# Cross attention of sixteen heads: value products in eleven bursts per head instead of eight, and the turn of the maxima ahead of a burst

## The chip, the cores and the metric

The kernel runs on one core of one Trainium2 chip. The metric is the device time of one execution in microseconds (us). TensorE (PE in the rows) does the matrix products, ScalarE (ACT) the exponentials and copies, VectorE (DVE) the reductions, GpSimd (POOL) large additions, and SyncE (SP) issues the DMAs.

## What is computed

One Perceiver layer: cross attention of 512 queries over 8192 context rows, a linear attention, and a mixture of experts. Only the cross attention matters here (16 heads of 32 columns, float32):

```python
q = layernorm(x) @ Wq + bq          # 512 x 512
k = ctx @ Wk + bk                   # 8192 x 512
v = ctx @ Wv + bv
scores = einsum('bhqd,bhkd->bhqk', q, k) / sqrt(32)
attn = softmax(scores, axis=-1)     # over 8192 keys
out = einsum('bhqk,bhkd->bhqd', attn, v)
```

## The kernel before

`project_context` projects the context, `attend` runs the sixteen heads, `finish` does the rest. The change lies in `attend` alone.

A head has 64 key tiles of 128 keys; 4 tiles are a **quad**, so a head has 16 quads. In `attend` each step k from 0 to 63 of a head h does two products on TensorE, one behind the other:

- `scores` (L621): the scores of key tile k of head h, 128 keys by 512 queries, with high and low parts stacked (97 rows). ScalarE makes the exponentials of it (L761) into `prob`, a ring of 32 tiles.
- `unit` (L600): scores of a later head in the other layout, 128 queries by 512 keys, 64 of them per head, running 8 ahead: steps 0 to 55 do units 8 to 63 of head h+1, steps 56 to 63 units 0 to 7 of head h+2. VectorE reduces each to a maximum (L693), and after unit 63 all 64 to one (`mx`, L697).

Both kinds have three PSUM banks each: a score product waits until the exponential of three tiles ago is done, a unit until the reduction of three units ago is done.

Between steps TensorE does **bursts**. `values` (L635) multiplies `prob` with the values of whole quads, 4 tiles side by side in column groups of 32; each product is two passes in the trace. In the code before, a burst is always one octet (two quads): seven in head h at steps 11, 19, 27, ..., 59, and the last octet of head h-1 at step 3 of head h. The denominators (sums of exponentials) are split by `OWNER`: quads marked B are added up by GpSimd (L729 the first two of a head, L732 each further one), quads marked P go through TensorE inside the burst (L644). `denominators` (L652) puts the sum of GpSimd into `den_ps` for head h-1; `DEN_AT = 1` places it after octet 1, at step 19.

The **turn**: after the maxima of head h+1 are complete, `turn` (L607) multiplies `mx` with the identity, so that the maxima lie in one row, in the first row of a PSUM bank of the units; ScalarE copies it, negated, into `q2` (`copy_turn`, L765). It stands behind unit 1 of head h+2 (step 57), and unit 2 waits for the copy because it uses the bank. ScalarE also copies the output of head h-1 (`values_out`, L769) and its denominators (`denominators_out`, L775).

Every engine runs its list in order. Heads 0 and 1 and heads 14 and 15 are written out; heads 2 to 13 are a loop of six passes, two heads each, so there are five jumps back. In head 15 no units are left; `LAST_OWNER` is its split, and the free unit banks double the score banks.

Of the kernel before, what the change touches and what calls it, by code (L numbers as in the profile page):

```python
# [18 lines left out]
ACT = mybir.ActivationFunctionType  # L19
# [8 lines left out]
H = 16  # L28
HD = D // H
KB = 512  # L30
BLOCKS = KEYS // KB
KT = KEYS // P
# [2 lines left out]
QUADS = KT // 4  # L35
SLOTS = 32
AHEAD = 8
OCTETS = QUADS // 2
DEN_AT = 1
UNITS = C * (KEYS // 512)  # L40
PARTS = UNITS + 1
BANKS = 3
# [1 line left out]

OWNER = "BBBBPBBPBBPBBPBP"
LAST_OWNER = "BBBBPPBPPBPPBPPP"


class Chain:
# [411 lines left out]
def owners(h):  # L463

    return LAST_OWNER if isinstance(h, int) and h == H - 1 else OWNER

# [5 lines left out]
def pe_quads(own):  # L472
    return [q for q in range(QUADS) if own[q] == "P"]
# [7 lines left out]
def attend(nc, scratch, ident, ones, stacks, maxima, o_part, den_d):  # L481
# [10 lines left out]
    with ExitStack() as ctx:  # L492
# [85 lines left out]
        def units_beside(q):  # L578

            return [(1 + (4 * q + j + AHEAD) // UNITS, (4 * q + j + AHEAD) % UNITS) for j in range(4)]  # L580
# [5 lines left out]
        @block.tensor  # L586
        def _(pe):
            def unit(i, u, h, base, n):

                c, t = n // C, n % C  # L590
                per = UNITS // LOADS
                if n % per == 0 and not first_pair(i):
                    pe.wait_ge(keys_in[u][n // per], 48 * i)
                if n == 0:
                    pe.wait_ge(q1_in[u], 48 * i)
                freed = n - free_at(u, n)
                pe.wait_ge(part_done, base + freed - (freed <= 0))
                if n == 2:
                    pe.wait_ge(turn_copied, h)
                pe.matmul(pass1[bank_of(u, n)][:, :], q1[0:KS, u, t * P:(t + 1) * P],  # L600
                          keys[0:KS, u, c * 512:(c + 1) * 512], start=True, stop=True).then_inc(p1_ready, 1)

            def turn(u, h):

                pe.wait_ge(part_done, PARTS * (h + 1))
                for t in range(C):
                    m = pe.matmul(pass1[bank_of(1 - u, 2)][0:1, t * P:(t + 1) * P], mx[:, t:t + 1], ident[:, :], start=True, stop=True)  # L607
                m.then_inc(turned, 1)

            def scores(i, u, h, base, k, first):  # L610
                if is_last(h):
                    ago = 2 if k < 2 else 5
                    if not 2 <= k < 5:
                        pe.wait_ge(exp_done, base + k - ago)
                elif not (first and u == 0 and k < BANKS):
                    pe.wait_ge(exp_done, base + k - free_at(u, k))
                if k == 0:
                    if not first:
                        pe.wait_ge(q2_in[u], 48 * i)
                    pe.wait_ge(turn_copied, h + 1)  # L620
                pe.matmul(score_bank(u, h, k)[:, :], keys[0:KM, u, k * P:(k + 1) * P], q2[0:KM, u, :],  # L621
                          start=True, stop=True).then_inc(score_ready, 1)

            def values(i, u, h, o, first):

                own = owners(h)
                if o == 0:
                    pe.wait_ge(v_in[u], 16 * (i + 1))
                    if not first:
                        pe.wait_ge(o_evac, h)  # L630
                if is_last(h):
                    pe.wait_ge(exp_done, KT * h + 8 * (o + 1))
                for q in (2 * o, 2 * o + 1):
                    for j in range(4):
                        m = pe.matmul(out_ps[j * HD:(j + 1) * HD, :], vh[:, u, 4 * q + j, :], prob[:, (4 * q + j) % SLOTS, :],  # L635
                                      start=q == 0, stop=q == QUADS - 1)
                    m.then_inc(pv_done, 1)
                for q in (2 * o, 2 * o + 1):
                    if q not in pe_quads(own):
                        continue  # L640
                    if q == pe_quads(own)[0] and not first:
                        pe.wait_ge(den_evac, h)
                    for j in range(4):
                        m = pe.matmul(den_ps[j * HD:(j + 1) * HD, :], ones[:, 0:HD], prob[:, (4 * q + j) % SLOTS, :],  # L644
                                      start=q == pe_quads(own)[0], stop=False)
                    m.then_inc(den_fed, 1)

            def denominators(u, h):
                own = owners(h)
                pe.wait_ge(pool_added, pool_adds(OWNER) * h + pool_adds(own))  # L650
                for j in range(4):
                    m = pe.matmul(den_ps[j * HD:(j + 1) * HD, :], ones[:, 0:HD], pool_sum[:, u, j * S:(j + 1) * S], start=False, stop=True)  # L652
                m.then_inc(den_done, 1)

            def pair(i, first, last):
                for u in range(2):
                    h = 2 * i + u
                    exps, parts_done = KT * h, [PARTS * (h + d) for d in (1, 2)]
                    fresh = first and u == 0
                    before = (i, 0) if u else (i - 1, 1)  # L660
                    for q in range(QUADS):
                        for j, (d, n) in enumerate(units_beside(q)):
                            scores(i, u, h, exps, 4 * q + j, first)
                            if not last or u + d < 2:
                                unit(i + (u + d) // 2, (u + d) % 2, h + d, parts_done[d - 1], n)
                            if n == 1 and not (last and u == 1):
                                turn((u + d - 1) % 2, h + d - 1)
                        o = q // 2 - 1
                        if q % 2 or (o < 0 and fresh):
                            continue  # L670
                        if o < 0:
                            if is_last(h):
                                pe.wait_ge(exp_done, KT * h)
                            values(*before, h - 1, OCTETS - 1, first and u == 1)
                        else:
                            values(i, u, h, o, fresh)
                        if o == DEN_AT and not fresh:
                            denominators(1 - u, h - 1)

            pair(0, True, False)  # L680
            with pe.Fori(1, H // 2 - 1) as i:
                pair(i, False, False)
            pair(H // 2 - 1, False, True)
            values(H // 2 - 1, 1, H - 1, OCTETS - 1, False)
            denominators(1, H - 1)

        @block.vector
# [56 lines left out]

        @block.scalar
        def _(act):
            def exponentials(u, h, q, js, first):
                for j in js:
                    k = 4 * q + j
                    if j == 0:  # L750
                        ago = SLOTS // 4
                        back, at = (0, q - ago) if q >= ago else (1, q - ago + QUADS)
                        if not (first and u == 0 and back):
                            act.wait_ge(pv_done, QUADS * (h - back) + at + 1)
                            own = owners(h - back)
                            if at in pe_quads(own):
                                act.wait_ge(den_fed, len(pe_quads(OWNER)) * (h - back) + pe_quads(own).index(at) + 1)
                            else:
                                act.wait_ge(pool_added, pool_adds(OWNER) * (h - back) + max(pool_adds(own, at), 1))
                    act.wait_ge(score_ready, KT * h + k + 1)  # L760
                    act.activation(prob[:, k % SLOTS, :], score_bank(u, h, k)[:, :], ACT.Exp, scale=1.0 / math.sqrt(HD)).then_inc(exp_done, 1)  # L761

            def copy_turn(u, h):
                act.wait_ge(turned, h + 1)
# [12 lines left out]
            def pair(i, first, last):  # L777
                for u in range(2):
                    h = 2 * i + u
                    for q in range(QUADS):  # L780
                        exponentials(u, h, q, (0, 1), first)
                        d, n = units_beside(q)[1]
                        if n == 1 and not (last and u == 1):
                            copy_turn((u + d - 1) % 2, h + d - 1)
                        exponentials(u, h, q, (2, 3), first)
                        if q == 1 and not (first and u == 0):
                            values_out(h - 1)
                        if q == 2 * DEN_AT + 3 and not (first and u == 0):
                            denominators_out((u + 1) % 2, h - 1, first)

            pair(0, True, False)
# [669 lines left out]
```

## Time and profile before

| | |
|---|---|
| runs | 1576.8, 1578.98, 1578.98 us; median 1578.98 us |
| profiled execution | 1577.08 us, of it span 1575.4 us |
| busy in the span | PE 1496.5, DVE 864.9, POOL 810.2, ACT 722.2 us |
| heads of attention | from about 410 to 1320 us of the span |

The busy time of TensorE is modelled: a product counts as busy from its start until its modelled end, and products overlap. For this kernel the distance between the starts of two rows says more than the busy share. Start to start of two products is 0.23 to 0.24 us where nothing holds them.

### The profile page before, as it was taken

The page shows a single profiled execution, that of the slowest core. Times are in us where ns is not written, and L with a number is a line of the kernel's source. Part 1 is how long each engine was busy: PE and PEld are TensorE (multiplying, and loading weights), DVE is VectorE, ACT ScalarE, POOL GpSimd, SP SyncE. Part 2 cuts the span into 40 slices and gives each one's busy share as a digit, 9 for nine tenths or more (in the row PEclk, how much of TensorE's full clock was granted, in tenths as well). Part 3 has the DMA queues.
Part 4 walks back from the last instruction along what each step waited for, and adds up shares of the span by engine and source line. Part 5 has one row for each costly group of instructions (what it writes and reads, how often), then busy time and mean ns, then how long its engine had stood idle before and what let it go on. Part 6 is the DMA issues. An engine that isn't in the chain of part 4 may idle for free. (4 is left out here: it accounts for less than half of the span.)

```text
span 1575.4 us, 24461 instructions
## 1 busy us (share of the span) xinstructions
PE 1496.5 (95%) x7828; PEld 909.9 (58%) x7828; DVE 864.9 (55%) x1355; ACT 722.2 (46%) x1292; POOL 810.2 (51%) x206
## 2 busy tenths in 40 slices
PE   8999999999999999999999999999999986889899
PEld 6678888888544444444444444444444432567677
DVE  4343343333777667676767666676676701445442
ACT  4222222222466665565655565665565673441210
POOL 5000000000479779779778778877877974231242
PEclk9999999999999999999999999999999998889999
DMA  8277666765432332322323323223224003120020
GB/s 272 86 232 226 192 189 201 224 188 153 159 92 67 88 83 66 97 72 65 97 72 78 85 72 84 79 74 89 72 73 93 23 1 117 48 81 28 20 87 28
DMA packets 90682, 163.68 MB, mean 104 GB/s; under 512 B 8625, under 2 KB 41649, under 8 KB 83186
## 3 DMA queue, kind: packets, MB, share of 16 engines
q1 hardware_dynamic: 90610, 162.86, 35.9%
q8 instruction: 29, 0.48, 0.1%
q14 instruction: 43, 0.35, 0.1%
HBM read 102.14 MB, written 53.61 MB: 99 GB/s over the span
## 5 line engine op out<-in xcount | busy, mean ns | idle before, releaser
L693 DVE TENSOR_REDUCE parts<-pass 128x1 f32<-128x512 f32 x952 | 583.9, 683 | 268.1 <-PE pass L600 267.5
L732 POOL TENSOR_TENSOR pool_sum<-prob,pool_sum 128x2048 f32<-128x2048 f32 x140 | 641.2, 4580 | 59.3 <-ACT prob L761 49.3
L761 ACT ACTIVATE prob<-score 128x512 f32<-128x512 f32 x992 | 517.1, 614 | 333.6 <-PE score L621 321.2
L621 PE MATMUL score<-q,keys 97*128 97x512 f32 x992 | 410.9, 418 | 10.8 <-ACT prob L761 9.7
L600 PE MATMUL pass<-keys,q 96*128 96x512 f32 x952 | 411.3, 432 | 7.2 <-ACT q L765 4.7
L729 POOL TENSOR_TENSOR pool_sum<-prob 128x2048 f32<-128x2048 f32 x16 | 73.3, 4579 | 515.2 <-ACT prob L761 515.2
L621 PEld LDWEIGHTS score<-q,keys 97*128 97x128 f32 x992 | 188.4, 190 | 152.9 <-issue 109.3
L600 PEld LDWEIGHTS pass<-keys,q 96*128 96x128 f32 x952 | 180.2, 189 | 135.0 <-DVE parts L693 112.6
L635 PE MATMUL out_ps<-prob,vh 128*32 128x512 f32 x2048 | 249.1, 604 | 5.4 <-ACT prob L761 4.4
L249 ACT ACTIVATE khi<-proj,bk_sb 128x512 fp32r<-128x512 f32 x64 | 43.9, 690 | 223.0 <-PE proj L385 211.0
L635 PEld LDWEIGHTS out_ps<-prob,vh 128*32 128x32 f32 x2048 | 53.9, 110 | 118.5 <-issue 111.8
L945 POOL TENSOR_TENSOR w_low<-w_raw,w_high 128x2048 fp32r<-128x2048 f32 x13 | 59.6, 4586 | 113.6 <-ACT w_high L1141 113.6
L317 DVE SCALAR_TENSOR_TENSOR klo<-proj,bk_sb,khi 128x512 fp32r<-128x512 f32 x64 | 47.8, 750 | 123.8 <-ACT khi L249 123.8
L385 PE MATMUL proj<-chi,whi 128*128 128x512 f32 x256 | 101.7, 397 | 6.7 <-DVE clo L297 6.7
L385 PE MATMUL proj<-clo,whi 128*128 128x512 f32 x256 | 101.6, 397 | 0.0
L385 PE MATMUL proj<-chi,wlo 128*128 128x512 f32 x256 | 101.6, 397 | 0.0
L398 PE MATMUL proj<-whi,chi 128*128 128x512 f32 x256 | 100.0, 390 | 0.4 <-ACT o_part L256 0.4
L398 PE MATMUL proj<-whi,clo 128*128 128x512 f32 x256 | 99.8, 390 | 0.0
L398 PE MATMUL proj<-wlo,chi 128*128 128x512 f32 x256 | 99.8, 390 | 0.0
L644 PE MATMUL den_ps<-prob,ones 128*32 128x512 f32 x672 | 87.8, 598 | 0.0
L327 DVE COPY o_part<-proj 128x512 f32<-128x512 f32 x32 | 22.0, 692 | 85.9 <-PE proj L398 85.9
L385 PEld LDWEIGHTS proj<-chi,whi 128*128 128x128 f32 x256 | 49.0, 191 | 17.6 <-DVE clo L297 6.7
(192 smaller groups left out, 1325.5 us busy)
## 6 DMA issues: line engine op xcount, KB each, us to landing
keys<-keys_high SPq DMA_DIRECT2D x112, 256.0 KB, 4.6
keys_high<-khi SPq DMA_DIRECT2D x16, 1024.0 KB, 4.4
keys_low<-klo SPq DMA_DIRECT2D x16, 1024.0 KB, 7.8
values<-o_part SPq DMA_DIRECT2D x16, 1024.0 KB, 9.1
vh<-values SPq DMA_DIRECT2D x16, 1024.0 KB, 4.8
o_part<-in_ctxT SPq DMA_DIRECT2D x15, 1024.0 KB, 11.1
keys<-keys_low SPq DMA_DIRECT2D x56, 256.0 KB, 4.2
w_raw<-in_experts SPq DMA_DIRECT2D x8, 1024.0 KB, 5.2
```

What stands on the lines that cost most here:

```text
L317: dve.scalar_tensor_tensor(klo[:, u, g, :], bank[g][:, :], bk[:, g:g + 1], khi[:, u, g, :].bitcast(F32), ALU.add, ALU.subtract).then_inc(k ...
L385: m = pe.matmul(bank[g][:, :], w[:, 0, c, g * P:(g + 1) * P], x[:, u, c, :], start=c == 0 and n == 0, stop=c == C - 1 and n == 2)
L398: m = pe.matmul(bank[4 + t % 2][:, :], x[:, u, c, t * P:(t + 1) * P], w[:, 1, c, :], start=c == 0 and n == 0, stop=c == C - 1 and n == 2)
L600: pe.matmul(pass1[bank_of(u, n)][:, :], q1[0:KS, u, t * P:(t + 1) * P], keys[0:KS, u, c * 512:(c + 1) * 512], start=True, stop=True).then_ ...
L621: pe.matmul(score_bank(u, h, k)[:, :], keys[0:KM, u, k * P:(k + 1) * P], q2[0:KM, u, :], start=True, stop=True).then_inc(score_ready, 1)
L635: m = pe.matmul(out_ps[j * HD:(j + 1) * HD, :], vh[:, u, 4 * q + j, :], prob[:, (4 * q + j) % SLOTS, :], start=q == 0, stop=q == QUADS - 1)
L644: m = pe.matmul(den_ps[j * HD:(j + 1) * HD, :], ones[:, 0:HD], prob[:, (4 * q + j) % SLOTS, :], start=q == pe_quads(own)[0], stop=False)
L693: dve.tensor_reduce(parts[:, n % C, n // C:n // C + 1], pass1[bank_of(u, n)][:, :], AX.X, ALU.max).then_inc(part_done, 1)
L729: pool.tensor_tensor(pool_sum[:, u, :], four(quads[0]), four(q), ALU.add).then_inc(pool_added, 1)
L732: pool.tensor_tensor(pool_sum[:, u, :], four(q), pool_sum[:, u, :], ALU.add).then_inc(pool_added, 1)
L761: act.activation(prob[:, k % SLOTS, :], score_bank(u, h, k)[:, :], ACT.Exp, scale=1.0 / math.sqrt(HD)).then_inc(exp_done, 1)
L945: pool.tensor_tensor(wlo[:, w % 2], raw[:, w % RING], whi[:, w % 2].bitcast(F32), ALU.subtract).then_inc(w_lo, 1)
```

## The change

Nine lines of tables and the loops over them. The diff, cut to its core:

```diff
-OCTETS = QUADS // 2
-DEN_AT = 1
+BURSTS = {6: (0,), 12: (1,), 18: (2, 3), 24: (4,), 30: (5, 6), 36: (7,), 42: (8, 9), 48: (10,), 54: (11,), 60: (12, 13)}
+TAIL_AT, TAIL = 2, (14, 15)
+DEN_AT, TURN_AT = 24, 60
...
-OWNER = "BBBBPBBPBBPBBPBP"
-LAST_OWNER = "BBBBPPBPPBPPBPPP"
+OWNER = "BBBBBBBPBBPPBPBP"
+LAST_OWNER = "BBBBBBPPBPPPBPPP"
...
-                if n == 2:
+                if n == 5:
                     pe.wait_ge(turn_copied, h)
...
-            def turn(u, h):
-
-                pe.wait_ge(part_done, PARTS * (h + 1))
+            def turn(u, h, beside):
+
+                pe.wait_ge(part_done, PARTS * (h + 1) + (3 if beside else 0))
...
-            def values(i, u, h, o, first):
+            def values(i, u, h, quads, first):
...
                 if is_last(h):
-                    pe.wait_ge(exp_done, KT * h + 8 * (o + 1))
-                for q in (2 * o, 2 * o + 1):
+                    pe.wait_ge(exp_done, KT * h + 4 * (quads[-1] + 1))
+                for q in quads:
...
+                    for k in range(KT):
+                        d, n = units_beside(k // 4)[k % 4]
+                        scores(i, u, h, exps, k, first)
+                        if not last or u + d < 2:
+                            unit(i + (u + d) // 2, (u + d) % 2, h + d, parts_done[d - 1], n)
+                        if k == TAIL_AT and not fresh:
                             if is_last(h):
                                 pe.wait_ge(exp_done, KT * h)
-                            values(*before, h - 1, OCTETS - 1, first and u == 1)
-                        else:
-                            values(i, u, h, o, fresh)
-                        if o == DEN_AT and not fresh:
+                            values(*before, h - 1, TAIL, first and u == 1)
+                        if k == TURN_AT and not (last and u == 1):
+                            turn(1 - u, h + 1, not last)
+                        if k in BURSTS:
+                            values(i, u, h, BURSTS[k], fresh)
+                        if k == DEN_AT and not fresh:
                             denominators(1 - u, h - 1)
...
+                    for k in range(KT):
+                        if k == TAIL_AT + 1 and not (first and u == 0):
                             values_out(h - 1)
-                        if q == 2 * DEN_AT + 3 and not (first and u == 0):
+                        exponential(u, h, k, first)
+                        if k == TURN_AT and not (last and u == 1):
+                            copy_turn(1 - u, h + 1)
+                        if k == DEN_AT + 3 and not (first and u == 0):
                             denominators_out((u + 1) % 2, h - 1, first)
```

Bursts now stand after every sixth step: quad 0 alone after step 6, quad 1 after 12, quads 2 and 3 after 18, and so on; quads 14 and 15 follow after step 2 of the next head. `OWNER` still has five quads for TensorE and eleven for GpSimd; `LAST_OWNER` has eight and eight where it had nine and seven. The last product of the denominators moves from step 19 to step 24, the turn from step 57 to step 60, where unit 4 has been issued and the turn waits for the reductions of units 0 to 2 as well; unit 5 takes over the wait for the copy. The waits of GpSimd and SyncE are the same in the code; both stand on counts that other engines now reach at other steps.

TensorE around the turn in head 1, whose steps are written out, before. `score` are score products, `pass1x` units, `mx` the turn, `out_ps` a burst's value products, `den_ps` its denominators; `x4` is the number of products:

```order
L621 MATMUL score0<-q2,keys 128x512 [waits exp_done]
L600 MATMUL pass11<-keys,q1 128x512 [waits part_done,q1_in1,keys_in10]
L621 MATMUL score1<-q2,keys 128x512 [waits exp_done]
L600 MATMUL pass12<-keys,q1 128x512 [waits part_done]
L607 MATMUL pass10<-ident,mx 1x128 [waits part_done]
L607 MATMUL pass10<-ident,mx 1x128 x3
L621 MATMUL score2<-q2,keys 128x512 [waits exp_done]
L600 MATMUL pass10<-keys,q1 128x512 [waits turn_copied,part_done]
L621 MATMUL score0<-q2,keys 128x512 [waits exp_done]
L600 MATMUL pass11<-keys,q1 128x512 [waits part_done]
L635 MATMUL out_ps<-prob,vh 32x512 x8
L644 MATMUL den_ps<-prob,ones 32x512 x4
```

And with the change:

```order
L622 MATMUL score2<-q2,keys 128x512 [waits exp_done]
L601 MATMUL pass10<-keys,q1 128x512 [waits part_done]
L622 MATMUL score0<-q2,keys 128x512 [waits exp_done]
L601 MATMUL pass11<-keys,q1 128x512 [waits part_done]
L622 MATMUL score1<-q2,keys 128x512 [waits exp_done]
L601 MATMUL pass12<-keys,q1 128x512 [waits part_done]
L608 MATMUL pass10<-ident,mx 1x128 [waits part_done]
L608 MATMUL pass10<-ident,mx 1x128 x3
L636 MATMUL out_ps<-prob,vh 32x512 x8
L645 MATMUL den_ps<-prob,ones 32x512 x4
L622 MATMUL score2<-q2,keys 128x512 [waits exp_done]
L601 MATMUL pass10<-keys,q1 128x512 [waits turn_copied,part_done]
```

Before, the turn is followed by a score product and by the unit that waits for `turn_copied`; now the burst stands between the turn and that unit, and three more units stand ahead of the turn.

TensorE at the start of head 2 (the first head in the loop; the register rows set up waits), from the score product of key tile 2 on, before:

```order
L621 MATMUL score2<-q2,keys 128x512 [waits exp_done]
L597 REGISTER_ALU
L600 MATMUL pass12<-keys,q1 128x512 [waits part_done]
L616 REGISTER_ALU
L621 MATMUL score0<-q2,keys 128x512 [waits exp_done]
L597 REGISTER_ALU
L600 MATMUL pass10<-keys,q1 128x512 [waits part_done]
L635 MATMUL out_ps<-prob,vh 32x512 x8
L644 MATMUL den_ps<-prob,ones 32x512 x4
```

And with the change:

```order
L622 MATMUL score2<-q2,keys 128x512 [waits exp_done]
L598 REGISTER_ALU
L601 MATMUL pass12<-keys,q1 128x512 [waits part_done]
L636 MATMUL out_ps<-prob,vh 32x512 x8
L645 MATMUL den_ps<-prob,ones 32x512 x4
L617 REGISTER_ALU
L622 MATMUL score0<-q2,keys 128x512 [waits exp_done]
L598 REGISTER_ALU
L601 MATMUL pass10<-keys,q1 128x512 [waits part_done]
```

The burst with the last quads of the head before now comes one score product earlier, ahead of the one (tile 3) that waits for the exponential of tile 0.

## Rows read from the trace of the kernel before

**Rows 1.** Who waited for whom, 500 to 1260 us: total us, times, longest us.

```profile
ACT prob L761 <- PE score L621: 279.8, 126, 5.6
DVE parts L693 <- PE pass L600: 238.8, 123, 5.3
```

**Rows 2.** Timeline of TensorE, one octet: start us, us, engine line op, operands, count.

```profile
759.60 1.92 PE L635 MATMUL out_ps<-prob,vh 128*32 128x512 f32 x16
761.45 0.50 PE L621 MATMUL score<-q,keys 97*128 97x512 f32 x1
...
762.03 0.40 PE L621 MATMUL score<-q,keys 97*128 97x512 f32 x1
...
764.17 0.50 PE L600 MATMUL pass<-keys,q 96*128 96x512 f32 x1
...
765.37 0.50 PE L600 MATMUL pass<-keys,q 96*128 96x512 f32 x1
765.80 1.92 PE L635 MATMUL out_ps<-prob,vh 128*32 128x512 f32 x16
...
768.51 0.50 PE L621 MATMUL score<-q,keys 97*128 97x512 f32 x1
```

**Rows 3.** Timeline of TensorE and VectorE around a turn.

```profile
795.86 0.50 PE L621 MATMUL score<-q,keys 97*128 97x512 f32 x1
...
796.63 2.48 DVE L693 TENSOR_REDUCE parts<-pass 128x1 f32<-128x512 f32 x4 [2.17 <-PE pass L600]
...
799.15 0.22 DVE L697 TENSOR_REDUCE mx<-parts 128x4 f32<-128x64 f32 x1
...
799.60 1.03 PE L607 MATMUL pass<-ident,mx 128*1 128x128 f32 x8
...
800.56 0.51 PE L621 MATMUL score<-q,keys 97*128 97x512 f32 x1
...
801.94 0.40 PE L600 MATMUL pass<-keys,q 96*128 96x512 f32 x1
...
802.27 0.64 PE L635 MATMUL out_ps<-prob,vh 128*32 128x512 f32 x4
```

**Rows 4.** First additions of heads 1, 6, 7 and 14 in the timeline of GpSimd.

```profile
470.87 4.58 POOL L729 TENSOR_TENSOR pool_sum<-prob 128x2048 f32<-128x2048 f32 x1 [7.39 <-ACT prob L761]
...
758.02 4.58 POOL L729 TENSOR_TENSOR pool_sum<-prob 128x2048 f32<-128x2048 f32 x1 [9.09 <-ACT prob L761]
...
814.71 4.58 POOL L729 TENSOR_TENSOR pool_sum<-prob 128x2048 f32<-128x2048 f32 x1 [7.24 <-ACT prob L761]
...
1222.25 4.56 POOL L729 TENSOR_TENSOR pool_sum<-prob 128x2048 f32<-128x2048 f32 x1 [7.31 <-ACT prob L761]
```

**Rows 5.** Timeline of TensorE and ScalarE around a jump back of the loop.

```profile
748.78 0.51 PE L621 MATMUL score<-q,keys 97*128 97x512 f32 x1 [0.21 <-ACT prob L761]
...
750.06 0.39 PE L600 MATMUL pass<-keys,q 96*128 96x512 f32 x1
...
751.24 2.07 ACT L761 ACTIVATE prob<-score 128x512 f32<-128x512 f32 x4 [2.20 <-issue]
...
751.89 0.50 PE L621 MATMUL score<-q,keys 97*128 97x512 f32 x1 [1.44 <-ACT prob L761]
```

**Rows 6.** Stretch from 1100 to 1105 us: us, busy us (instructions) of PE, PEld, DVE, ACT, POOL, PEclk, DMA share, GB/s.

```profile
1100.00:1105.00 5.00, 5.00 (x22) 1.18 (x25) 0.69 (x1) 1.12 (x3) 0.00 (x0) 0.50 0.23 56
```

**Rows 7.** Timeline of TensorE and ScalarE in head 15.

```profile
1273.92 0.50 PE L621 MATMUL pass<-q,keys 97*128 97x512 f32 x1
...
1301.70 0.97 PE L621 MATMUL pass<-q,keys 97*128 97x512 f32 x3
...
1302.32 1.57 ACT L761 ACTIVATE prob<-pass 128x512 f32<-128x512 f32 x3 [1.42 <-PE pass L621]
...
1304.43 1.92 PE L635 MATMUL out_ps<-prob,vh 128*32 128x512 f32 x16 [0.47 <-ACT prob L761]
...
1316.19 1.92 PE L635 MATMUL out_ps<-prob,vh 128*32 128x512 f32 x16 [1.54 <-ACT prob L761]
```

More of the change, by code:

```diff
@@ L622, in scores @@
                           start=True, stop=True).then_inc(score_ready, 1)
-            def values(i, u, h, o, first):
+            def values(i, u, h, quads, first):
                 own = owners(h)
-                if o == 0:
+                if quads[0] == 0:
                     pe.wait_ge(v_in[u], 16 * (i + 1))
@@ L637, in values @@
                     m.then_inc(pv_done, 1)
-                for q in (2 * o, 2 * o + 1):
+                for q in quads:
                     if q not in pe_quads(own):
@@ L660, in pair @@
                     before = (i, 0) if u else (i - 1, 1)
[L661 to L671, printed above, removed]
+                    for k in range(KT):
[4 more added lines that the diff above has]
+                        if k == TAIL_AT and not fresh:
                             if is_last(h):
                                 pe.wait_ge(exp_done, KT * h)
-                            values(*before, h - 1, OCTETS - 1, first and u == 1)
-                        else:
-                            values(i, u, h, o, fresh)
-                        if o == DEN_AT and not fresh:
+                            values(*before, h - 1, TAIL, first and u == 1)
[4 more added lines that the diff above has]
+                        if k == DEN_AT and not fresh:
                             denominators(1 - u, h - 1)
@@ L683, in _ @@
             pair(H // 2 - 1, False, True)
-            values(H // 2 - 1, 1, H - 1, OCTETS - 1, False)
+            values(H // 2 - 1, 1, H - 1, TAIL, False)
             denominators(1, H - 1)
@@ L746, in _, with exponential @@
         def _(act):
[L747 to L761, printed above, removed]
+            def exponential(u, h, k, first):
+                q = k // 4
+                if k % 4 == 0:
+                    ago = SLOTS // 4
+                    back, at = (0, q - ago) if q >= ago else (1, q - ago + QUADS)
+                    if not (first and u == 0 and back):
+                        act.wait_ge(pv_done, QUADS * (h - back) + at + 1)
+                        own = owners(h - back)
+                        if at in pe_quads(own):
+                            act.wait_ge(den_fed, len(pe_quads(OWNER)) * (h - back) + pe_quads(own).index(at) + 1)
+                        else:
+                            act.wait_ge(pool_added, pool_adds(OWNER) * (h - back) + max(pool_adds(own, at), 1))
+                act.wait_ge(score_ready, KT * h + k + 1)
+                act.activation(prob[:, k % SLOTS, :], score_bank(u, h, k)[:, :], ACT.Exp, scale=1.0 / math.sqrt(HD)).then_inc(exp_done, 1)
             def copy_turn(u, h):
@@ L779, in pair @@
                     h = 2 * i + u
[L780 to L786, printed above, removed]
+                    for k in range(KT):
+                        if k == TAIL_AT + 1 and not (first and u == 0):
                             values_out(h - 1)
-                        if q == 2 * DEN_AT + 3 and not (first and u == 0):
+                        exponential(u, h, k, first)
+                        if k == TURN_AT and not (last and u == 1):
+                            copy_turn(1 - u, h + 1)
+                        if k == DEN_AT + 3 and not (first and u == 0):
                             denominators_out((u + 1) % 2, h - 1, first)
```

## The prediction

> **What bounds the kernel now.** I read the list of waits of the attention stage first, then the timeline of TensorE step by step, then the first additions of GpSimd as a clock that ticks once per head. The waits say that ScalarE and VectorE stand idle for TensorE (279.8 and 238.8 us) [rows 1], so TensorE's list sets the pace. What the list loses must be read from start to start. An octet [rows 2]: the eight steps run from 761.45 to 765.80, 4.35 us; the burst from 765.80 to 768.51, 2.71 us with one group of denominators, and 1.85 us without (759.60 to 761.45). The difference, 0.86, is one quad's worth of four products in two passes. So a burst is 0.86 per quad (value quads and denominator quads alike) plus 0.13 for the change over (1.85 less 1.72).
>
> Within the eight steps the first takes 0.58 (761.45 to 762.03), since nothing is in flight behind a burst. The next four take 0.47 each. Unit 5 of the octet starts 2.72 after the first score product (764.17) and is the first in the long form of 0.50 us, a restart after a wait. From there on the steps go at VectorE's pace: four reductions in 2.48 us [rows 3] make 0.61 apart, more than 0.47, and three banks are used up after five units. Two whole steps at this pace lie in each octet. From the last unit to the burst it is 0.43 (765.37 to 765.80), and 0.33 where nothing had held the unit (801.94 to 802.27) [rows 3].
>
> A head adds up: seven sections of 4.34, the one with the turn 6.41 (795.86 to 802.27) [rows 3], 22 quads of 0.86 (16 value, 5 denominator, the last product) and 8 times 0.13: 30.4 + 6.4 + 18.9 + 1.0 = 56.7 us. The first additions of heads 6 and 7 are 814.71 - 758.02 = 56.69 apart [rows 4]. The account closes, so I use it for the new order.
>
> **Part one: bursts after six steps.** The work in quads stays the same, 22 of 0.86. Bursts rise from 8 to 11, so three more change overs: 0.39. Sections become one of four steps (3 to 6), and ten of six. A section of six ends just where the octet's trouble starts: 2.72 to unit 5, then 0.43: 3.15. If unit 5 is not held at all it is 2.47 + 0.23 + 0.33 = 3.03. In the octet unit 5 is held by only 0.02 us, but it already pays the restart, so I take 3.15 and keep 3.03. The section of four is 0.58 + 2 x 0.47 + 0.57 = 2.09. Does VectorE catch up over the shortest burst? Section plus one quad is 3.15 + 0.99 = 4.14; its six reductions begin 0.77 after the section [rows 3] and end at 0.77 + 5 x 0.61 + 0.68 = 4.50, while the next one can't begin before 4.91. It does. ScalarE's exponentials are 0.49 to 0.52 apart, so they are no tighter.
>
> A burst of one quad alone isn't in the trace, and there are two per head. By difference it is 0.99; from above, 1.23, the busy 1.04 of eight products (half of a 1.92 row, with its fill) and 0.19 for the load behind it; from below 0.86. I take 0.99, as the bursts of two and three quads lie on one line. The ends are +0.5 and -0.3 us per head.
>
> **Part two: the turn.** Now the turn waits at step 57 for `mx`, the next score product starts 0.96 later (799.60 to 800.56) and unit 2 waits for the copy [rows 3]. In the new place the section starts with unit 63, whose reduction ends at 0.77 + 0.68 = 1.45; `mx` with its gaps takes 0.30 more; the reductions of units 0 to 2 end at 1.75 + 1.22 + 0.68 = 3.65. Unit 4 would be followed at 3.55, so the turn waits a little and starts at 3.72, and the burst 0.96 later, at 4.68. That is 1.53 over a plain section, where before it is 6.41 - 4.34 = 2.07. The copy of 0.6 us lies under the burst of 2.71 that follows; if that cover were gone, unit 5 would pay it, about 0.8.
>
> Head: 2.09 + 8 x 3.15 + 4.68 + 3.15 (steps 61 to 2) = 35.12, plus 18.92, plus 11 x 0.13 = 1.43: **55.47 us**, 1.2 less than before.
>
> **Part three: the jump back.** At each of the five jumps ScalarE is idle for 2.20 us with nothing to wait for ("issue"), and the score product of tile 3 then waits 1.44 for the exponential of tile 0 [rows 5]. With the tail burst at step 2 this score product comes behind 2.71 us of burst, and exponential 0 is done in that time: 751.24 is 1.2 us behind the last unit (750.06), the burst ends 3 us behind it. What stays is the small wait of score product 0 for the exponential two tiles back (0.21 idle at 748.78, with its restart about 0.4). Between the first additions of head 1 and head 14 lie 1222.25 - 470.87 = 751.4 us [rows 4]. Thirteen heads of 55.47 and five times 0.4 are 723.1. So this part gives 28.3 us. It is more than 13 x 1.2 + 5 x 1.4 = 22.6, because the clock falls: from 1100 to 1105 TensorE has a granted clock of 0.50, the level of 1.2 GHz [rows 6], right behind the fifth jump. The account without falls (13 x 56.7 + 5 x 1.8) is 746, so they cost about 5 us, and they should go with the idle time that stood before them.
>
> The Trainium skill (Runtime: NRT & Kernel Launch, Instruction fetch mechanics) says that a taken branch to a page that is not at hand must be fetched first. ScalarE's 2.20 us at the jump agrees. By this rule the stall is not removed, only covered.
>
> **Part four: first and last heads.** Head 0 has three more bursts and the same shorter sections: 1.2. Head 14 has no units after step 55; its turn still waits for `mx`: 1.1 with the shorter way to the tail. In head 15 TensorE and ScalarE take turns [rows 7]: a burst ends at 1301.70, the first exponential starts 0.62 later, they come 0.49 apart, and the next burst, which needs four of them, starts at 1304.43, 2.73 after. From the end of head 14's tail burst (1273.92) to the last value burst (1316.19) it is 42.27. In the new order a burst needs three exponentials of its section (2.24) or one (then the six score products bind, 1.5). Four sections need three (2.24, or about 1.8 where ScalarE still has one queued: 8.1 together), six are bound by the products (9.2), the first of four steps takes 1.3: 18.6. The bursts in between are 14 value quads, 6 denominator quads and the last product, 21 x 0.86, and ten times 0.13: 19.4. Together 38.0 to 38.1, a gain of 4.2, between 2.5 and 5.5. GpSimd has seven additions there, the last one ready after exponential 51 and done before the end.
>
> **Costs that stay at nothing.** GpSimd: ten additions of 4.65 spacing are 46.5 of 55.5 us. It idles 7 to 9 us before each head's first [rows 4]. The last one (quad 14) ends about when the next head starts, 20 us ahead of the product at step 24 that needs it; ring slots are needed 9 us or more after their quad was added. ScalarE's copy of the denominators follows at step 27, ahead of the first denominator quad (7) at step 36. SyncE queues its store of them in front of the loads of q1 and of keys for head h+3; these start some 3 us later and are wanted from step 56 on, over 20 us later. The copy of the output stands ahead of exponential 3 but lies under the burst, as the denominator products follow the last value product.
>
> **Sum.** 28.3 + 1.2 + 1.1 + 4.2 = 34.8 us. The profiled execution took 1577.08, which gives 1542.3; the median of the runs is 1.9 above it: **1544 us**.
>
> **Rivals.** (a) Sections run free at 3.03: 9 x 0.12 for 15 heads is 16 more, 1528. For it: 0.02 us decide. Against: every octet shows the restart. (b) The jump still costs. If TensorE's own jump stalls too, or the clock still falls, five times 1.8 or the 5 us of falls come back: 1550 to 1555. For it: TensorE jumps as well. Against: it passed its jump with 0.21 idle. By the same page every engine could stall as ScalarE does; the rows of TensorE don't show it. (c) Small prices add up (single quads at 1.23: +7; the turn 0.4 later in each head: +6; head 15 at its low end: +2): 1559. (d) Slower: the clock falls in every head. A fall costs 2 to 3 us; the gain is 2.3 us per head, so one fall per head decides it, and two give 1544 + 15 x 5 = 1619. It would need idle time of TensorE like the 1.44 at the jump; in the new order the longest that I find is some 0.3 ahead of the turn.
>
> The Trainium skill (TensorEngine Tiling (Array Packing), Key Properties) says that a change of tiling mode drains TensorE, which speaks against this change: a head now changes 22 times where it was 16. The rows hold this price already (0.13, and the slow first and last step), and I find no other.
>
> **How the numbers follow.** Forecast 0.62 (1535 to 1550), (a) 0.12, (b) 0.12, (c) 0.10, (d) 0.04. The range 1531 to 1557 leaves out (d), most of (c) and half of (a). About 0.2% is what a measurement can tell here. Only (d) is slower: faster 0.94, same 0.02, slower 0.04.
>
> **What would show it.** First additions 55.5 apart in plain heads and at most 0.5 more over a jump; six steps in 3.0 to 3.2 us, burst of one quad near 1.0; the turn's product 3.7 after its section starts and no wait of unit 5 for the copy; no wait of 1.4 behind a jump and a granted clock of 1.00 from 500 to 1260 us; 38 us from tail to last burst in head 15. Wrong would be: waits of ScalarE for GpSimd's sums, heads over 56 us, or a clock below 1 in plain heads.

## The result

The changed kernel takes 1541.51 us (median of four, 1538.0 to 1543.4) against 1578.38 us before: ratio 0.9761, 95% interval 0.9736 to 0.9786, so 37 us or 2.4% faster. A second measurement on the chip of the last experiments gave 1540.12 and 0.9761. The forecast was 1544 with 1531 to 1557.

The profiled execution took 1543.42 us, its span is 1541.7 us, 33.7 less than before. Where the time went shows first in the additions of GpSimd that open a head (timeline, as [rows 4]), heads 1, 5, 6, 7 and 14:

```profile
473.29 4.59 POOL L727 TENSOR_TENSOR pool_sum<-prob 128x2048 f32<-128x2048 f32 x1 [7.84 <-ACT prob L758]
...
695.24 4.58 POOL L727 TENSOR_TENSOR pool_sum<-prob 128x2048 f32<-128x2048 f32 x1 [8.73 <-ACT prob L758]
...
750.95 4.59 POOL L727 TENSOR_TENSOR pool_sum<-prob 128x2048 f32<-128x2048 f32 x1 [9.17 <-ACT prob L758]
...
806.17 4.58 POOL L727 TENSOR_TENSOR pool_sum<-prob 128x2048 f32<-128x2048 f32 x1 [8.68 <-ACT prob L758]
...
1194.33 4.59 POOL L727 TENSOR_TENSOR pool_sum<-prob 128x2048 f32<-128x2048 f32 x1 [8.91 <-ACT prob L758]
```

A plain head is 806.17 - 750.95 = 55.22 us (56.69 in [rows 4]), a head over a jump 750.95 - 695.24 = 55.71. From head 1 to head 14 it is 721.0 us instead of 751.4: 30.3 of the 33.7.

The timeline of TensorE at the first bursts of a head answers to [rows 2]:

```profile
748.66 1.06 PE L636 MATMUL out_ps<-prob,vh 128*32 128x512 f32 x8
749.66 0.50 PE L622 MATMUL score<-q,keys 97*128 97x512 f32 x1
...
752.38 0.51 PE L601 MATMUL pass<-keys,q 96*128 96x512 f32 x1
752.81 1.06 PE L636 MATMUL out_ps<-prob,vh 128*32 128x512 f32 x8
753.81 0.50 PE L622 MATMUL score<-q,keys 97*128 97x512 f32 x1
```

A section of six takes 3.15 us (749.66 to 752.81) and ends right behind its unit 5, still in the long form with its restart. A burst of one quad takes 1.00 us.

The turn, TensorE and VectorE, answers to [rows 3]:

```profile
733.14 0.50 PE L622 MATMUL score<-q,keys 97*128 97x512 f32 x1
...
734.64 0.22 DVE L695 TENSOR_REDUCE mx<-parts 128x4 f32<-128x64 f32 x1
...
736.84 0.93 PE L608 MATMUL pass<-ident,mx 128*1 128x128 f32 x7
737.50 0.63 PE L636 MATMUL out_ps<-prob,vh 128*32 128x512 f32 x3
737.60 0.27 PE L608 MATMUL pass<-ident,mx 128*1 128x128 f32 x1
...
740.38 0.50 PE L622 MATMUL score<-q,keys 97*128 97x512 f32 x1
740.72 0.39 PE L601 MATMUL pass<-keys,q 96*128 96x512 f32 x1
```

It starts 3.70 us into its section. The burst starts 0.66 behind it, with the last product of the turn among the first value products, and unit 5 (740.72) waits for no copy.

Around a jump back, TensorE and ScalarE, as [rows 5]:

```profile
742.28 0.50 PE L622 MATMUL score<-q,keys 97*128 97x512 f32 x1 [0.22 <-ACT prob L758]
...
743.55 0.40 PE L601 MATMUL pass<-keys,q 96*128 96x512 f32 x1
743.88 1.92 PE L636 MATMUL out_ps<-prob,vh 128*32 128x512 f32 x16
...
744.88 0.60 ACT L758 ACTIVATE prob<-score 128x512 f32<-128x512 f32 x1 [2.39 <-issue]
...
746.59 0.50 PE L622 MATMUL score<-q,keys 97*128 97x512 f32 x1
```

ScalarE still stands 2.39 us, but TensorE is in its burst from 743.88 on and goes on at 746.59 without a wait. In the list of waits of TensorE, 500 to 1200 us, this is all that is left (us in total, times, longest):

```profile
PE score L622 <- ACT prob L758: 1.2, 6, 0.2
PE pass L601 <- DVE parts L691: 0.2, 1, 0.2
```

The stretches before and after the first heads show the clock (columns as in [rows 6]). The first fence is the kernel before, the second the changed one:

```profile
410.00:425.00 15.00, 15.00 (x71) 8.48 (x70) 12.02 (x20) 10.11 (x20) 9.73 (x3) 0.89 0.58 196
500.00:1200.00 700.00, 682.41 (x3774) 333.12 (x3772) 477.46 (x787) 418.63 (x812) 554.56 (x122) 0.99 0.31 79
```

```profile
410.00:425.00 15.00, 15.00 (x56) 8.81 (x59) 11.07 (x18) 10.05 (x19) 6.50 (x2) 0.71 0.42 159
500.00:1200.00 700.00, 696.09 (x3944) 355.94 (x3935) 499.56 (x821) 432.90 (x845) 575.44 (x127) 1.00 0.32 83
```

From 500 to 1200 us the granted clock is 1.00 and no fall is left. At the entry to the heads it is lower than before, 0.71 against 0.89 of full speed over 15 us, which is 15 x 0.18 = 2.7 us of full-speed work lost in this execution. The first score product of the heads, in this execution and in the profile of the second measurement of the same kernel, and the same stretch in that one:

```profile
408.72 0.76 PE L622 MATMUL score<-q,keys 97*128 97x512 f32 x1 [1.06 <-PEq L86]
```

```profile
406.02 0.76 PE L622 MATMUL score<-q,keys 97*128 97x512 f32 x1 [1.06 <-PEq L86]
410.00:425.00 15.00, 14.58 (x73) 8.05 (x71) 11.61 (x19) 9.90 (x20) 10.19 (x3) 0.96 0.43 138
```

The heads start 2.70 us earlier there, behind code that the change doesn't touch, and the first addition of head 1 follows after 63.02 us instead of 64.57. From head 1 to head 14 both take the same (721.07 and 721.04 us). So how long the clock stays low at the entry differs between executions of one kernel, and the 2.7 us can't be put down to the change.

Head 15, TensorE, as [rows 7]:

```profile
1243.56 0.73 PE L622 MATMUL pass<-q,keys 97*128 97x512 f32 x2
...
1248.42 0.50 PE L622 MATMUL score<-q,keys 97*128 97x512 f32 x1
...
1250.94 1.92 PE L636 MATMUL out_ps<-prob,vh 128*32 128x512 f32 x16 [0.85 <-ACT prob L758]
...
1256.25 0.50 PE L622 MATMUL score<-q,keys 97*128 97x512 f32 x1
...
1258.41 1.92 PE L636 MATMUL out_ps<-prob,vh 128*32 128x512 f32 x16 [0.51 <-ACT prob L758]
...
1282.83 1.92 PE L636 MATMUL out_ps<-prob,vh 128*32 128x512 f32 x16 [1.20 <-ACT prob L758]
```

From the tail burst's end to the last value burst it is 39.27 us instead of 42.27.

### The profile page after: what moved, and what is told of

Same layout as the page of the kernel before. It is cut to its first block and busy times, and to the rows that moved or that the text cites. A ratio compares the mean times of both kernels' runs of the same rounds, so it can differ in the third digit from the quotient of the medians.

```text
span 1541.7 us, 24447 instructions
## 1 busy us (share of the span) xinstructions
PE 1479.2 (96%) x7820; PEld 920.2 (60%) x7820; DVE 867.9 (56%) x1355; ACT 720.2 (47%) x1292; POOL 815.3 (53%) x207
## 5 line engine op out<-in xcount | busy, mean ns | idle before, releaser
L601 PE MATMUL pass<-keys,q 96*128 96x512 f32 x952 | 396.8, 417 | 1.5 <-DVE parts L691 0.2
L636 PE MATMUL out_ps<-prob,vh 128*32 128x512 f32 x2048 | 259.6, 602 | 3.2 <-ACT prob L758 3.1
L940 POOL TENSOR_TENSOR w_low<-w_raw,w_high 128x2048 fp32r<-128x2048 f32 x13 | 59.6, 4586 | 113.5 <-ACT w_high L1136 113.5
```

The source lines that it names most:

```text
L940: pool.tensor_tensor(wlo[:, w % 2], raw[:, w % RING], whi[:, w % 2].bitcast(F32), ALU.subtract).then_inc(w_lo, 1)
```

## The experiments

All of them are edits of the changed kernel unless said otherwise. Theory: three causes of about equal size (sections that end before VectorE's pace takes hold, the turn ahead of a burst, ScalarE's jump covered by a burst), and a fourth, small one in head 15. Rivals: one of them alone; or the bursts themselves.

**Octets, with the turn at its new place.** Tail burst at step 4, so the jump isn't covered.

```diff
-BURSTS = {6: (0,), 12: (1,), 18: (2, 3), 24: (4,), 30: (5, 6), 36: (7,), 42: (8, 9), 48: (10,), 54: (11,), 60: (12, 13)}
-TAIL_AT, TAIL = 2, (14, 15)
-DEN_AT, TURN_AT = 24, 60
+BURSTS = {8 * o + 12: (2 * o, 2 * o + 1) for o in range(7)}
+TAIL_AT, TAIL = 4, (14, 15)
+DEN_AT, TURN_AT = 20, 60
```

> Bursts of two quads every eight steps again (steps 12, 20, ..., 60, tail at step 4), but the new place of the turn, step 60 ahead of a burst, and the new table of owners stay. My account: octet sections of 4.35 us come back, the turn's section falls from 6.4 to about 5.6, so 0.8 us per head are won over the kernel before and the wait of 1.4 us at each jump is back: about 1566 us. Rival 'it is the turn that pays': near 1542. Rival 'nothing but the covered jump and the clock pays': near 1578.

Measured: 1565.29 us, ratio 0.9918 (0.9887 to 0.9949). Plain heads are 55.96 us apart, 0.73 less than before. So in octets the new place of the turn gives 0.7 us per head, some 11 us, where the medians show 14, and neither rival fits. The table of owners changed too; it is tried alone below and is worth nothing.

**The tail burst one step later.**

```diff
-TAIL_AT, TAIL = 2, (14, 15)
+TAIL_AT, TAIL = 3, (14, 15)
```

> The changed kernel with the tail burst at step 3 instead of 2, so that the score product that waits for the exponential of tile 0 stands ahead of the burst again. My account: the wait of 1.4 to 1.7 us comes back five times, the section 61 to 3 has seven steps (about 0.1 us more per head beside the shorter one after it), and the clock may fall behind some of the jumps, as before: 1549 to 1556 us, with granted clock below 1.00 behind a jump in some stretch. Rival 'the jump was not covered but gone for another reason': 1541 to 1543.

Measured: 1557.38 us, ratio 0.9867 (0.9823 to 0.9911). Timeline of TensorE at a jump, and the waits of TensorE from 500 to 1200 us:

```profile
746.63 0.39 PE L601 MATMUL pass<-keys,q 96*128 96x512 f32 x1
748.92 0.50 PE L622 MATMUL score<-q,keys 97*128 97x512 f32 x1 [1.90 <-ACT prob L758]
```

```profile
PE score L622 <- ACT prob L758: 9.7, 11, 2.0
```

The wait is back with 1.9 us. At one jump, in the head that is 59.64 us long, the rows behind it show more (timeline of TensorE, then the busy time in stretches, columns as in [rows 6]):

```profile
862.19 0.50 PE L622 MATMUL score<-q,keys 97*128 97x512 f32 x1 [2.02 <-ACT prob L758]
862.84 3.11 PE L636 MATMUL out_ps<-prob,vh 128*32 128x512 f32 x16
```

```profile
860.00:865.00 5.00, 2.98 (x19) 0.95 (x22) 1.84 (x3) 2.06 (x4) 0.00 (x0) 0.84 0.67 162
865.00:870.00 5.00, 5.00 (x31) 1.67 (x24) 1.89 (x3) 2.17 (x4) 0.00 (x0) 0.81 0.53 188
```

Behind a wait of 2.02 us the mean granted clock is 0.84 and 0.81, and a burst of two quads takes 3.11 us instead of 1.92. Plain heads cost only 0.1 more (55.32), heads over a jump 57.5 to 59.6 instead of 55.7. One step of one burst is worth 16 us by the medians (13 by the two profiled executions), a little more than expected.

**The turn back at step 57**, with its old wait.

```diff
-DEN_AT, TURN_AT = 24, 60
+DEN_AT, TURN_AT = 24, 57
-                if n == 5:
+                if n == 2:
...
-                pe.wait_ge(part_done, PARTS * (h + 1) + (3 if beside else 0))
+                pe.wait_ge(part_done, PARTS * (h + 1))
```

> The changed kernel with the turn back at step 57 and the wait for its copy at unit 2, as before the change. My account: the turn waits for mx until about 1.95 us in its section, unit 2 for the copy until 3.7 us, and the burst starts at 5.1 instead of 4.4 us: 0.7 us per head, 1552 us. Rival 'the place of the turn is indifferent, VectorE sets the section anyway': 1542. Rival 'the turn pays most of the 37 us': above 1565.

Measured: 1545.45 us, ratio 0.9798 (0.9763 to 0.9832). Plain heads are 55.76 us apart instead of 55.22, 0.54 more, but heads over a jump only 0.34 more (56.04 for 55.70). From head 1 to head 14 it is 5.5 us, and the medians show 4 to 5. So the place of the turn matters, by less than expected (0.7 per head, 1552 us): the section with the turn takes 4.91 us (731.15 to 736.06), where 5.1 was expected, against 4.36 in the changed kernel (788.79 to 793.15).

**Bursts after every fifth step**, thirteen per head.

```diff
...
+BURSTS = {6: (0,), 10: (1,), 15: (2,), 20: (3,), 25: (4,), 30: (5, 6), 35: (7,), 40: (8,), 45: (9,), 50: (10, 11), 55: (12,), 60: (13,)}
-DEN_AT, TURN_AT = 24, 60
+DEN_AT, TURN_AT = 25, 60
-OWNER = "BBBBBBBPBBPPBPBP"
+OWNER = "BBBBBBBPBPBBPPBP"
```

> Thirteen bursts per head, after every fifth step (6, 10, 15, ..., 60, tail at 2); quads owned by TensorE 7, 9, 12, 13, 15, last denominators at step 25. My account: a section of five steps costs 2.56 us, since unit 5 with its restart does not occur, and a change over 0.13: (2.56 + 0.13) / 5 = 0.538 us per step against (3.14 + 0.13) / 6 = 0.545, and the maxima are complete before the turn's section: 54.4 us per head against 55.2, 1530 us. Rival 'each burst costs more than 0.13, because the short ones drain TensorE': two more bursts per head make it slower, 1545 us or more.

> The thirteen bursts after every fifth step again, now beside the changed kernel: 0.8 us per head in 13 heads and as much in the first, some 12 to 14 us below the changed kernel, 1527 us. If its lead came from the chip or the run, within 4 us of it.

Measured: 1527.06 us, ratio 0.9675 (0.9641 to 0.9709), and in the second run beside the changed kernel 1529.02 us, ratio 0.9684 (0.9659 to 0.9710), 11 us below it, where 12 to 14 were expected. Plain heads are 54.40 us apart; 54.4 was expected. The timeline of TensorE at the turn:

```profile
782.57 0.50 PE L622 MATMUL score<-q,keys 97*128 97x512 f32 x1
...
785.38 0.93 PE L608 MATMUL pass<-ident,mx 128*1 128x128 f32 x7
786.04 0.63 PE L636 MATMUL out_ps<-prob,vh 128*32 128x512 f32 x3
```

The turn stands 2.81 us into its section. Two more bursts per head make the kernel faster, which is against the rival that short bursts are dear. This version beats both kernels.

**Bursts after every fourth step**, fifteen per head.

```diff
...
+BURSTS = {4 * q + 6: (q,) for q in range(14)}
-DEN_AT, TURN_AT = 24, 60
+DEN_AT, TURN_AT = 26, 58
-OWNER = "BBBBBBBPBBPPBPBP"
+OWNER = "BBBBBBBPBPBBPPBP"
```

> Fifteen bursts per head, one quad after every fourth step (6, 10, ..., 58, tail of two quads at 2), turn at step 58. My account: a section of four steps costs 2.09 and a change over 0.13, 0.555 us per step against 0.545 in the changed kernel, but the turn's section is shorter: 55.2 to 55.9 us per head, 1541 to 1550 us. Rival 'change overs are free, only VectorE's pace counts': below 1532. Rival 'a change over costs 0.4 or more in short bursts': 1560 or more.

Measured: 1567.81 us, ratio 0.9927 (0.9903 to 0.9950); plain heads 56.6 us. That is beyond what I had expected, yet the rows price a step as I did:

```profile
756.81 0.50 PE L622 MATMUL score<-q,keys 97*128 97x512 f32 x1
...
758.87 1.06 PE L636 MATMUL out_ps<-prob,vh 128*32 128x512 f32 x8
759.87 0.50 PE L622 MATMUL score<-q,keys 97*128 97x512 f32 x1
...
799.08 0.40 PE L601 MATMUL pass<-keys,q 96*128 96x512 f32 x1
800.68 0.93 PE L608 MATMUL pass<-ident,mx 128*1 128x128 f32 x7 [1.20 <-DVE parts L691]
```

Section 2.06, burst 1.00. Most of the loss is in two places that my plan left: the turn's section is too short for VectorE, and the turn waits 1.20 to 1.6 us; and between step 58 and the tail at step 2 lies a section of eight steps at VectorE's pace. With them the account is 13 x 2.06 + 4.36 (turn) + 4.34 (eight steps) + 18.9 + 15 x 0.13 = 56.3, of the 56.6 measured. So this run doesn't speak for a dearer change over either, though its time lies where that rival had put it.

A smaller part of the loss comes from the clock. Two of its heads over a jump take 58.6 us instead of 56.9, and in both the granted clock falls behind the wait of the turn. One of them, TensorE and then the stretch (columns as in [rows 6]):

```profile
1086.08 1.58 PE L608 MATMUL pass<-ident,mx 128*1 128x128 f32 x7 [1.55 <-DVE parts L691]
1085.00:1090.00 5.00, 3.92 (x24) 2.00 (x24) 1.03 (x2) 0.58 (x1) 0.27 (x1) 0.66 0.01 2
```

This is a wait for VectorE and stands ahead of the loop's jump, so a fall doesn't need the jump.

**The old table of owners.**

```diff
-DEN_AT, TURN_AT = 24, 60
+DEN_AT, TURN_AT = 18, 60
-OWNER = "BBBBBBBPBBPPBPBP"
+OWNER = "BBBBPBBPBBPBBPBP"
```

> The changed kernel with the old table of owners for heads 0 to 14 (quads 4, 7, 10, 13, 15 on TensorE) and the last denominators at step 18, which quad 4 on TensorE asks for. My account: the same work in the same number of bursts, GpSimd with slack in either order: 1541 to 1543 us. Rival 'the new table is needed for GpSimd or for VectorE to keep up over the bursts': 1547 or more.

Measured: 1540.05 us, ratio 0.9754 (0.9711 to 0.9798): no difference that the spread of the runs would show. The table and the place of the last denominators are worth nothing by themselves.

**Maxima over half of the columns**, in the kernel before and in the changed one.

```diff
-                dve.tensor_reduce(parts[:, n % C, n // C:n // C + 1], pass1[bank_of(u, n)][:, :], AX.X, ALU.max).then_inc(part_done, 1)
+                dve.tensor_reduce(parts[:, n % C, n // C:n // C + 1], pass1[bank_of(u, n)][:, 0:256], AX.X, ALU.max).then_inc(part_done, 1)
```

> The kernel before the change, with the maxima taken over half of each unit's 512 columns, which leaves the other half out of the maxima. It takes VectorE's pace away. My account: octet sections fall from 4.35 to about 4.0 us, the turn's section by 0.5 to 1 us, 3 to 3.5 us per head: 1530 us. Rival 'the octets are slow for another reason, ScalarE or issue': 1575 or more.

> The changed kernel with the same halved maxima. My account: sections of six fall from 3.14 to 3.03 us and the turn no longer waits for VectorE: 0.9 plus 0.5 us per head, 1521 us, so the two orders then lie some 10 us apart instead of 37. Rival 'the new order wins in itself, not against VectorE's pace': the distance stays near 37 us.

Measured: 1540.21 us (ratio 0.9752, 0.9711 to 0.9792), where 1530 was expected, and 1513.54 us (0.9594, 0.9552 to 0.9636), where 1521 was. An octet of the kernel before with its reductions shortened:

```profile
760.59 0.50 PE L621 MATMUL score<-q,keys 97*128 97x512 f32 x1
...
764.52 1.92 PE L635 MATMUL out_ps<-prob,vh 128*32 128x512 f32 x16
```

It is 3.93 us instead of 4.35, so VectorE's pace held the octets. Plain heads are 53.98 us (before) and 53.33 (changed): the orders lie 0.65 apart instead of 1.47, so rather more than half of what the change gives a plain head comes from VectorE's pace. But the kernels still lie 27 us apart, not the 10 that I had expected: my expectation left out the jump and head 15. Heads over a jump are 56.6 to 58.5 us in the first and 53.8 to 53.9 in the second; the five together are 20 us over plain heads in the first and 2.6 in the second.

**Octets with the jump covered.** As the first experiment, but the tail burst at step 2.

```diff
...
+BURSTS = {8 * o + 12: (2 * o, 2 * o + 1) for o in range(7)}
-DEN_AT, TURN_AT = 24, 60
+DEN_AT, TURN_AT = 20, 60
```

> The changed kernel once more, as the reference for the two beside it on the same chip: 1541 us, ratio to the kernel before 0.976; if the first measurement was off by its chip, outside 1538 to 1544.

> Octets at steps 12, 20, ..., 60 and the turn at 60 as in the first experiment, but the tail burst at step 2, so that only the jump is treated as in the change. Sections of six and ten steps cost together what two of eight do (3.14 + 5.55 against 8.70). My account: the wait behind each jump and the falls of the clock go, 5 x 1.5 to 2 and about 5 us: 1552 us, some 13 us below the 1565 of the kernel with the tail at step 4, and no clock below 1.00 from 500 to 1200 us. Rival 'the short sections keep the clock up, not the covered jump': 1560 or more, with falls of the clock.

Measured: 1548.84 us, ratio 0.9820 (0.9792 to 0.9849), beside 1540.12 for the changed kernel. Plain heads are 56.02 us as in the first experiment (55.96), heads over a jump 56.5 instead of 57.9 to 60.2. The granted clock of 500 to 1200 us, first in the first experiment, then in this one:

```profile
500.00:1200.00 700.00, 686.03 (x3800) 339.47 (x3799) 479.36 (x794) 423.10 (x817) 559.54 (x123) 0.99 0.31 80
```

```profile
500.00:1200.00 700.00, 694.44 (x3887) 345.67 (x3886) 488.59 (x808) 433.18 (x834) 565.37 (x125) 1.00 0.32 83
```

Covering the jump is worth 16 us by the medians (15 by the profiled heads 1 to 14), clock included. Moving the tail burst makes two sections of eight steps into one of six and one of ten, and the plain heads show that this gains nothing. The rival that short sections keep the clock up falls.

## Why the prediction was right, and where not

**The account from start to start** held. Section of six 3.15 (forecast 3.15), one quad 1.00 (0.99), turn 3.70 into its section (3.72), plain head 55.22 (55.47), head over a jump 55.71 (55.87). The causes, by the experiments: the jump 16 us (1565.3 to 1548.8; about 12 by the heads of the two first profiles), the turn 0.7 us per head or 11 us in octets and 4 to 5 us when it alone is put back in the new order, the shorter sections 0.8 per head (56.02 to 55.22) or 12 us at most, where the medians show 9, and head 15 3 us. These aren't independent: what one step is worth depends on the rest of the order and on how many jumps the clock falls behind, so they need not add up to 37.

**The turn and its burst** was one term that missed. I had the burst 0.96 behind the turn, as the score product was in [rows 3]. It starts 0.66 behind, and the step as a whole is 7.24 us from section to section instead of 4.68 + 2.71 = 7.39. That is 0.15 of the 0.25 us per head by which plain heads came out shorter than forecast, 3.2 us in 13 heads. The loop gave only 2 us more than forecast (30.3 for 28.3), since a head over a jump keeps 0.5 instead of 0.4, and the heads from 1 to 2 (55.83) and from 13 to 14 (55.43), outside the jumps, are 0.8 us longer together than two plain ones.

**Head 15** missed the other way: 39.27 us instead of 38.0 to 38.1. I took 8.1 us for the four sections that need three exponentials, with 1.8 where ScalarE still has one queued. They take 2.52, 2.16, 2.17 and 2.16, 9.0 in all, and those bound by products 1.60 instead of 1.54. The gain is 3.0, not 4.2, inside its bounds. What heads 0 and 14 gave (1.2 and 1.1 forecast) isn't separated from the entry to the heads here.

**The clock.** Its falls behind the jumps went, as forecast. Before, two of the five jumps had one: their heads took 60.29 and 61.72 us, the other three 58.4 to 58.8, so the falls cost about 5 us, as the forecast had it. What I had not in the sum is the entry to the heads, where the clock is low for some microseconds in both kernels: 0.89 over 15 us before, 0.71 and 0.96 in two executions of the changed kernel, the second of which passes part of its low stretch ahead of 410 us. In all three TensorE idles 1.05 or 1.06 us there at the change of blocks; what decides how long the clock stays low wasn't tried.

**The rivals.** (a) Free sections did not come: unit 5 pays its restart. (b) fell with the rows of the jump; by the tail at step 3, its price of 5 x 1.8 was too low. (c) did not come: the burst of one quad was 1.00 and the turn stood at 3.70; only head 15 went towards its low end. (d) did not come either, and the reason against it held, that a fall wants idle time: idle time of 2.02 us was followed by a lower clock behind a jump with the tail at step 3, and idle time of 1.55 us at the turn in the run with four steps, though only in two heads of that run. The changed kernel has no such wait at either place. The Trainium skill's rule on taken branches (Runtime: NRT & Kernel Launch, Instruction fetch mechanics) agrees with ScalarE's stall, which is 2.20 us before and 2.39 after: covered, not gone. The Trainium skill's rule that a change of tiling mode drains TensorE (TensorEngine Tiling (Array Packing), Key Properties) agrees with a price for each burst, but at the 0.13 us and the slow first step that the rows show it is no reason against more bursts: thirteen beat eleven, and eleven beat eight.

**Sum.** 34.8 us were forecast, 36.9 measured by the medians: 2 more in the loop, 1 less in head 15, and the rest within what single executions differ by. The profiled ones give 33.7 (1577.08 to 1543.42) and, with the second measurement, 37.8 (to 1539.30), with the same heads 1 to 14. That the total lies so near is partly luck: the misses in the loop and in head 15 have opposite signs.

## What to carry to other kernels

Where TensorE is filled from two sources and a slower engine empties its banks, place the side work so that a section ends when the banks are full: here six steps, better five, and not four with a long remainder. Put the burst directly ahead of the product that would wait, for a copy or for another engine's jump; one step too late cost 16 us. And plan the odd sections (turn, end of head) with the same account as the regular ones: they cost most in the run with four steps.

## What had not been expected of the hardware

A wait of TensorE of 1.4 to 2.0 us can cost more than itself: heads over a jump were 58.4 to 61.7 us before, 1.7 to 5.0 over a plain head, with granted clocks down to 0.50 in five microseconds [rows 6]. It doesn't always: three of these five jumps had no fall behind them, and waits at the turn of up to 1.6 us in the run with four steps mostly had none. And the small products of the turn (one column) mix with the value products behind them: their last one starts 0.10 us after the first value products, in the fence of the turn above, which no score product did in [rows 3].
